# Two mask flags instead of one, branched on ahead of slot 0, with mask pieces and first operands loaded in another order

## The chip, the cores and the metric

One core of a Trainium2 chip. The time is device microseconds of one execution; the median of three runs of the kernel before is 1140.19.

## What is computed

Cross-attention with grouped queries in float32: 8 batches, 256 query rows, 1601 context rows, width 256, 32 heads of 8 columns, 8 key/value heads, so 4 query heads share one. An additive mask of 8 x 256 x 1601 goes onto the scores. After the output projection come the residual and a layer norm.

```python
q = (x @ Wq + bq).reshape(B, 256, 8, 4, 8)        # k and v: (B, 1601, 8, 8)
scores = einsum('bkgld,bksd->bkgls', q, k) / sqrt(8) + mask
out = einsum('bkgls,bksd->bkgld', softmax(scores), v)
y = layernorm(reshape(out) @ Wo + bo + x) * gamma + beta
```

The mask drawn by the inputs is all zeros. The kernel finds this out at run time and then leaves the mask's work out.

## The kernel before, in words

A **pair** is two key/value heads of one batch; there are 32 pairs, 4 in each batch. Each pair has two passes. The **maximum pass** runs over 32 **chunks**: TensorE makes scores with 128 queries in rows and 401 context columns for two PSUM banks (tile PM, two buffers), and VectorE reduces them to row maxima (tile peaks). The **score pass** makes scores the other way round (tile PX, three banks, 52 steps of a pair), now with the negated maximum as three more rows of the operands; ScalarE takes the exponential (tile probs), and TensorE multiplies by the values (tile PO). Q and K are split by subtraction into three bf16 parts each and laid into the operand tiles q_op and k_op by DMAs from SBUF to SBUF (load_slot: twelve for Q, six for K). A **slot** is the stretch in which one pair's score pass runs while the following pairs' chunks run beside it; the order of the steps within a slot is written out by hand (the strings of ORDER), the same in both kernels, and all engines walk the same list.

What comes ahead of slot 0 is the part that matters here. Each engine has its own program, and its DMA issues stand in that program's order:

- SP loads x, the context in four parts and one half of batch 0's mask (load_x, load_mask), then pair 0's operands (load_first; the last K loads of its second head are issued by ScalarE in load_first_k), then those of pairs 1 and 2, then batch 1's x and context, then the transposed mask of batch 0 (load_maskT). Pair 3's operands follow as the first thing of slot 0. GpSimd loads the mask's other half.
- TensorE projects Q, K and V of batch 0 in the order of PROJECTION (L178), turns V by transposes, and then runs the 32 chunks of pair 0 and the first 8 of pair 1 (the lead, first_chunk L543). In between (FIRST_TURN, after three lead chunks) it transposes pair 0's maxima.
- VectorE splits Q and K (split_q, split_k, lines L306 to L313). In these 40 chunks it adds the mask and takes the maximum in one instruction (L870), with an accumulator read behind it; a marker instruction (go) stands before it. In all later chunks it takes a plain reduce (L888), and if there is a mask, TensorE adds it by a matmul with the identity.
- ScalarE evicts the projections, and then scans the whole mask: 16 pieces of 800 KB through five places of the tile probs (scan_load L767, scan L771), each an Abs with a sum. GpSimd adds these over the partitions (raise_flag L1012), and TensorE loads the flag and branches:

```python
            pe.wait_ge(flag_done, 1)
            go(pe)
            any_mask = pe.value_load(flag[0:1, 0:1].bitcast(I32))
            with pe.If(any_mask == 0):
                all_slots(False)
            with pe.Else():
                all_slots(True)
```

The two copies of the slots differ in the mask matmuls alone. Slot 0's first score matmul (L595) also waits for pair 0's maxima: VectorE negates them (L879), GpSimd splits them into three bf16 parts (L973 to L980), TensorE turns them (L577), VectorE copies them (L913), and GpSimd sends them into q_op by two small DMAs (load_max, L991).

Of the kernel before, what the change touches and what calls it, by code (L numbers as in the profile page):

```python
# [60 lines left out]
SCANS = 16  # L61
SCAN = LT * S * B // SCANS
SCAN_RING = 5
# [8 lines left out]


def first_chunk_of(k):

    return k // 16, k // 4 % 4, k // 2 % 2, k % 2
# [84 lines left out]
class Run:  # L161
# [5 lines left out]
    def __init__(self, px, pm):  # L167
        self.px, self.pm, self.e, self.px_use, self.pm_use, self.named = px, pm, 0, {}, {}, {}
# [8 lines left out]

PROJECTION = [("Q", 0), ("Q", 1), ("KV", 0), ("KV", 1), ("KV", 2), ("KV", 3), ("VT", 0), ("VT", 1)]  # L178


def build(nc, xT, xN, ctxT, maskN, maskT, mask_flat, wq, bq, wkv, bkv, wo, bo, gamma, beta, out):
    ctx = ExitStack()
    with ctx:
# [19 lines left out]
        warm = sb("warm", [P, LT])  # L203
# [19 lines left out]
        masked = sb("masked", [P, 2, 2, MB + 1], BF16)  # L223
# [5 lines left out]

        abs_sum = sb("abs_sum", [P, SCANS])  # L230
        abs_copy = sb("abs_copy", [P, SCANS])
        abs_total = sb("abs_total", [P, 1])
        flag = sb("flag", [P, 1])
# [28 lines left out]
        scan_loaded = [sem(f"scan_loaded{t}") for t in range(SCAN_RING)]  # L262
# [18 lines left out]
        flag_done = sem("flag_done")  # L281
# [7 lines left out]
        run = Run(len(PROJECTION), 0)  # L289
        FIRST_LEAD = run.lead  # L290
        run.pm = MCH + FIRST_LEAD
# [65 lines left out]
        def load_first_k(eng, u):  # L357
# [8 lines left out]
        def _(sp):  # L366
# [23 lines left out]
            def load_slot(b, p):  # L390
                for row, qpart, n in TERM_GROUPS:

                    sp.wait_ge(q_split, 4 * b + PART_STEP[qpart])
                    for u in range(2):
                        src = (2 * p + u) * HD
                        for half in range(2):
# [3 lines left out]
                              .then_inc(slot_loaded[p], 16)  # L400
                for row, _, n in reversed(TERM_GROUPS):

                    sp.wait_ge(k_split, 8 * b + 4 + PART_STEP[n - 1])
                    for u in range(2):
                        src = 64 + (2 * p + u) * HD
                        sp.dma_start(k_op[p][TILE * u + row:TILE * u + row + n * HD, :], k_part[src:src + HD, 0:n, :])\
                          .then_inc(slot_loaded[p], 16)

# [11 lines left out]
            def load_first():  # L420

                sp.wait_ge(pads_ready[0], 1)
                for row, qpart, n in TERM_GROUPS:
                    sp.wait_ge(q_split, PART_STEP[qpart])
                    for u in range(2):
                        for half in range(2):
                            a = (half * KVH + u) * HD
# [712 lines left out]
```

## Time and profile before

| what | value |
|---|---|
| median of 3 runs | 1140.19 us (1137.87 to 1141.13) |
| the profiled execution | 1141.85 us |
| its span, first to last instruction | 1139.8 us |
| mean granted TensorE clock | 0.962 |
| busy: TensorE, VectorE, ScalarE, GpSimd | 1084.6, 993.4, 971.5, 259.3 us |

The span is what the trace's times count from and to; the 2 us by which the execution is longer lie outside it. Engines in the rows are PE (TensorE matmuls), PEld (its weight loads), DVE (VectorE), ACT (ScalarE), POOL (GpSimd) and SP; a q behind the name means the engine's sequencer, which issues DMAs. A row of a timeline gives start and length in us, engine, line, operation, the tile written and the tiles read, shapes and a count; in brackets stands the idle time before it and what ended it. Busy time of PE is that of pipelined matmuls with modelled ends.

### The profile page before, as it was taken

What the parts mean: (1) busy time and instruction counts of PE and PEld (TensorE: products, weight loads), DVE (VectorE), ACT (ScalarE), POOL (GpSimd) and SP (SyncE); (2) the same over time, 40 slices, a digit from 0 to 9 for tenths busy, and PEclk for the clock granted to TensorE, in tenths of its full rate; (3) what the DMA queues carried; (4) which work ended last, traced back from release to release, by engine and by line L of the source; (5) the groups of instructions that cost most, each with busy time, mean ns of one, the idle gap of its engine ahead of it and who ended that gap; (6) DMA issues with size and microseconds to landing.
All of it is one profiled execution on the core that took longest, in us unless ns stands there. A gap on an engine that the chain in (4) does not pass through costs nothing.

```text
span 1139.8 us, 27308 instructions
## 1 busy us (share of the span) xinstructions
PE 1084.6 (95%) x10920; PEld 368.7 (32%) x10920; DVE 993.4 (87%) x1216; ACT 971.5 (85%) x1850; POOL 259.3 (23%) x442
## 2 busy tenths in 40 slices
PE   3869999999999999999999999999999999998995
PEld 1112333333333333333333333333333333332332
DVE  5878999989999999989999999999999899999901
ACT  3547899978998889978998889988999789988894
POOL 3000411135101531035101341025211351012000
PEclk8558999999999999999999999999999999999997
DMA  8960024111521024210331024210241113210000
GB/s 287 348 183 2 9 61 119 49 44 19 153 53 44 17 49 124 52 49 15 109 99 43 15 49 124 52 45 18 56 123 49 45 19 87 52 45 20 3 2 11
DMA packets 50161, 78.16 MB, mean 69 GB/s; under 512 B 8616, under 2 KB 42416, under 8 KB 50032
## 3 DMA queue, kind: packets, MB, share of 16 engines
q1 hardware_dynamic: 43304, 55.08, 18.8%
q10 hardware_dynamic: 3528, 14.32, 3.7%
q0 software_dynamic: 3200, 6.98, 1.8%
q8 instruction: 88, 1.44, 0.5%
q14 instruction: 41, 0.34, 0.1%
HBM read 57.71 MB, written 2.10 MB: 52 GB/s over the span
## 4 chain that ended last, share of the span: by engine, by line
PE 85%; DVE 5%; DMA 4%; issue 4%; ACT 2%; ACTq 0%; POOL 0%; POOLq 0%; DVEq 0%
PE PO L603 37%; PE PX L595 19%; PE PM L540 19%; PE PX L523 4%; DVE peaks L888 4%; DMA probs<-in_mask_flat 3%; PE PX L645 1%; PE PX L512 1%; PE PX L624 1%; ACT probs L807 1%; DMA bkv_sb<-in_bkv 1%; PE PX L534 1%; ACT probs L771 1%; PE PM L577 0%; PE PX L635 0%
## 5 line engine op out<-in xcount | busy, mean ns | idle before, releaser
L888 DVE TENSOR_REDUCE peaks<-PM 128x2 f32<-128x802 f32 x984 | 916.8, 986 | 65.6 <-PE PM L540 58.2
L807 ACT ACTIVATE probs<-PX 128x512 f32<-128x512 f32 (+1 forms) x1664 | 886.3, 595 | 66.3 <-PE PX L595 60.3
L603 PE MATMUL PO<-probs,v_op 128*32 128x256 f32 x6656 | 518.1, 391 | 0.2
L540 PE MATMUL PM<-k_op,q_op 48*128 48x401 bf16 x2048 | 378.4, 346 | 26.5 <-DMA k_op<-k_part 11.1
L595 PE MATMUL PX<-q_op,k_op 51*128 51x512 bf16 (+1 forms) x1664 | 348.3, 386 | 7.9 <-POOL flag L1012 7.6
L603 PEld LDWEIGHTS PO<-probs,v_op 128*32 128x32 f32 x6656 | 139.0, 108 | 223.3 <-issue 156.0
L540 PEld LDWEIGHTS PM<-k_op,q_op 48*128 48x128 bf16 x2048 | 102.5, 94 | 271.4 <-DVE peaks L888 109.1
L595 PEld LDWEIGHTS PX<-q_op,k_op 51*128 51x128 bf16 (+1 forms) x1664 | 115.2, 95 | 192.8 <-ACT probs L807 164.8
L1003 POOL TENSOR_TENSOR att<-oq_sb,recip 128x128 f32<-128x128 f32 x32 | 12.8, 400 | 425.3 <-DVE recip L919 425.3
L973 POOL CAST max_part<-neg_max 128x16 bf16<-128x16 f32 x32 | 6.3, 196 | 263.5 <-DVE neg_max L879 263.5
L991 POOL DMA_DIRECT2D q_op<-max_rows x64 | 38.6, 605 | 66.9 <-DVE max_rows L913 66.9
L523 PE MATMUL PX<-ctxT_sb,wkv_sb 128*128 128x400 f32 (+1 forms) x128 | 50.8, 523 | 1.7 <-DMA bkv_sb<-in_bkv 1.7
L870 DVE CUSTOM_DVE_ANT_1 masked<-PM,mask_sb 128x802 bf16<-128x802 f32 x40 | 38.3, 991 | 7.7 <-issue 5.4
L771 ACT ACTIVATE probs<-probs 128x1601 f32<-128x1601 f32 x16 | 24.6, 1538 | 22.9 <-DMA probs<-in_mask_flat 16.6
L919 DVE RECIPROCAL recip<-oq_sb 128x16 f32<-128x16 f32 x32 | 7.8, 244 | 36.7 <-ACT oq_sb L783 36.7
L742 ACT ACTIVATE vk_f<-PX,bkv_sb 128x400 f32<-128x400 f32 (+1 forms) x32 | 19.0, 594 | 19.9 <-PE PX L523 19.9
L523 PEld LDWEIGHTS PX<-ctxT_sb,wkv_sb 128*128 128x128 f32 x128 | 21.9, 189 | 18.5 <-ACT probs L807 4.8
L308 POOL TENSOR_TENSOR vk_f<-vk_f,k_part 64x800 f32<-64x800 f32 (+1 forms) x14 | 23.9, 1706 | 1.1
L512 PE MATMUL PX<-xT_sb,wq_sb 128*64 128x256 f32 x128 | 18.6, 418 | 5.6 <-DMA bq_sb<-in_bq 5.6
L313 POOL TENSOR_TENSOR k_part<-vk_f,k_part 64x800 bf16<-64x800 f32 (+1 forms) x14 | 22.4, 1603 | 1.1
L996 POOL COPY v_op<-v_all 128x208 f32<-128x208 f32 x33 | 13.1, 400 | 33.2 <-issue 25.7
L787 ACT ACTIVATE y_sb<-PX 128x512 f32<-128x512 f32 x7 | 4.2, 597 | 16.5 <-PE PX L645 16.5
(72 smaller groups left out, 333.9 us busy)
## 6 DMA issues: line engine op xcount, KB each, us to landing
probs<-in_mask_flat ACTq DMA_DIRECT2D x16, 800.5 KB, 11.9
ctxT_sb<-in_ctxT SPq DMA_DIRECT2D x24, 400.0 KB, 5.9
maskT_sb<-in_maskT SPq DMA_DIRECT2D x8, 896.0 KB, 6.8
mask_sb<-in_maskN POOLq DMA_DIRECT2D x8, 800.5 KB, 6.5
mask_sb<-in_maskN SPq DMA_DIRECT2D x8, 800.5 KB, 4.5
maskT_sb<-in_maskT SPq DMA_DIRECT2D x8, 640.0 KB
k_op<-k_part SPq DMA_DIRECT2D x63, 75.0 KB
ctxT_sb<-in_ctxT SPq DMA_DIRECT2D x8, 401.0 KB, 8.2
```

The source lines that it names most:

```text
L308: ops.tensor_tensor(src, src, part[:, 0, :], ALU.subtract).then_inc(step, 1)
L313: ops.tensor_tensor(part[:, 2, :], src, part[:, 1, :], ALU.subtract).then_inc(step, 1)
L512: last = nc.tensor.matmul(bank[half * KVH * HD:(half + 1) * KVH * HD, 0:L], lhsT=wq_sb[:, kt, 2 * half + k, :], rhs=xT_sb[:, kt, :], start ...
L523: last = nc.tensor.matmul(bank[:, 0:n], lhsT=wkv_sb[:, kt, :], rhs=ctxT_sb[:, kt, c * MB:c * MB + n], start=kt == 0, stop=kt == KT - 1)
L540: return nc.tensor.matmul(out, lhsT=q_op[p][TILE * u:TILE * u + PAD, col:col + P], rhs=k_op[p][TILE * u:TILE * u + PAD, s0:s0 + MB + 1], s ...
L595: nc.tensor.matmul(bank[0:n, :], lhsT=k_op[p][TILE * u:TILE * u + ROWS, st * P:st * P + n], rhs=q_op[p][TILE * u:TILE * u + ROWS, half * H ...
L603: last = nc.tensor.matmul(PO[32 * j:32 * j + VW, 0:L], lhsT=v_op[p][0:n, st, j % 2, w:w + VW], rhs=probs[0:n, ring, j, a:a + L], start=st ...
L771: nc.scalar.activation(scan_place(n), scan_place(n), ACT.Abs, accum_out=abs_sum[:, n:n + 1])\
L807: nc.scalar.activation(probs[0:n, (ST * p + st) % PRING, half * 2 + u, :], PX[use % 3][0:n, :], ACT.Exp).then_inc(px_taken, 1)
L870: nc.vector.tensor_tensor_reduce(out=masked[:, mod], in0=PM[mod][:, :, 0:MB + 1], in1=twice, scale=1.0, scalar=LOWEST, op0=ALU.add, op1=AL ...
L888: nc.vector.tensor_reduce(peaks[:, pair % 2, :, g, lt, c], PM[mod][:, :, 0:MB + 1], axis=AX.X, op=ALU.max)\
L991: pool.dma_start(q_op[p][TILE * u + PAD:TILE * u + ROWS, :], max_rows[u * n:(u + 1) * n, :])\
```

## The change

Two flags take the place of one. The **first** covers batch 0's mask: ScalarE scans its two halves between the evictions of the projections, TensorE adds the sums over the partitions by a matmul with a column of ones, and ScalarE copies the result into the flag. TensorE branches on it ahead of the first chunk; the chunks then take the form that later chunks have, a plain reduce on VectorE, with mask matmuls in the masked copy alone. The **second** flag covers the other seven batches, in 14 pieces of 800 KB through five buffers of their own; its sum is asked for ahead of lead chunk 3, and the branch stands between lead chunks 5 and 6. GpSimd's all-reduce goes, and so does the instruction behind it.

The order of DMAs changes: ScalarE issues pieces 0 to 3 from among its evictions and no longer the output weights; SP issues the other ten among pair 1's operands, then pair 2's, batch 1's x, the transposed mask once the maximum's rows have landed, pair 3's, and the output weights. Pair 0's Q loads are shared by SP and GpSimd. Its K operand comes in halves of 800 and 801 columns, and the chunks are ordered so that the first 16 use the first half. VectorE fills the four K operands with ones before the splits. From slot 0 on the steps are the same.

```diff
-SCANS = 16
-SCAN = LT * S * B // SCANS
-SCAN_RING = 5
+PIECES = LT * (B - 1)
+PIECE_RING = 5
+LEAD_FLAG, LEAD_FIRST = 3, 6
...
-PROJECTION = [("Q", 0), ("Q", 1), ("KV", 0), ("KV", 1), ("KV", 2), ("KV", 3), ("VT", 0), ("VT", 1)]
...
+PROJECTION = [("Q", 0), ("Q", 1), ("KV", 0), ("KV", 1), ("KV", 2), ("KV", 3), ("FLAG", 0), ("VT", 0), ("VT", 1)]
...
+def first_chunk_of(k):
+    return k // 8 % 2, k // 2 % 4, k // 16 * 2 + k % 2
...
+        early = probs[:].rearrange("p r j l -> p (r j l)")
...
+        def load_piece(eng, i):
+            if i >= PIECE_RING:
+                eng.wait_ge(abs_done, LT + i - PIECE_RING + 1)
+            b, t = 1 + i // LT, i % LT
+            eng.dma_start(pieces[:, i % PIECE_RING, :], maskN[b, t * P:(t + 1) * P, :])\
+                .then_inc(piece_loaded[i % PIECE_RING], 16)
+        def load_first_q(eng, u, loaded):
+            for row, qpart, n in TERM_GROUPS:
+                eng.wait_ge(q_split, PART_STEP[qpart])
+                for half in range(2):
+                    a = (half * KVH + u) * HD
+                    eng.dma_start(q_op[0][TILE * u + row:TILE * u + row + n * HD, half * HALF:(half + 1) * HALF],
+                                  q_part[a:a + HD, qpart:qpart + 1, :].to_broadcast([HD, n, HALF])).then_inc(loaded, 16)
+        def load_first_k(eng, h, which):
+            a, e = ((0, 2 * MB), (2 * MB, S))[h]
             for row, _, n in reversed(TERM_GROUPS):
-                eng.wait_ge(k_split, 4 + PART_STEP[n - 1])
-                eng.dma_start(k_op[0][TILE * u + row:TILE * u + row + n * HD, :], k_part[64 + u * HD:64 + (u + 1) * HD, 0:n, :])\
-                    .then_inc(slot_loaded[0], 16)
+                eng.wait_ge(k_split, 4 * h + PART_STEP[n - 1])
+                for u in which:
+                    eng.dma_start(k_op[0][TILE * u + row:TILE * u + row + n * HD, a:e],
+                                  k_part[64 + u * HD:64 + (u + 1) * HD, 0:n, a:e]).then_inc(first_k_loaded[h], 16)
...
             load_x(0)
             load_mask(0)
-            load_first()
-            for p in range(1, PAIRS - 1):
-                sp.wait_ge(pads_ready[p], 1)
-                load_slot(0, p)
+            sp.wait_ge(pads_ready[0], 1)
+            load_first_q(sp, 0, first_q_loaded)
+            load_first_k(sp, 0, (0, 1))
+            load_first_k(sp, 1, (0,))
+            load_piece(sp, 4)
+            sp.wait_ge(pads_ready[1], 1)
+            load_slot_q(0, 1, TERM_GROUPS[:1])
+            load_piece(sp, 5)
+            load_piece(sp, 6)
+            load_slot_q(0, 1, TERM_GROUPS[1:2])
+            load_piece(sp, 7)
+            load_slot_q(0, 1, TERM_GROUPS[2:])
+            load_piece(sp, 8)
+            load_slot_k(0, 1)
+            for i in range(9, PIECES):
+                load_piece(sp, i)
+            sp.wait_ge(pads_ready[2], 1)
+            load_slot(0, 2)
             load_x(1)
+            sp.wait_ge(max_loaded[0], 32)
             load_maskT(0, 0)
             load_maskT(0, 1)
+            sp.wait_ge(pads_ready[3], 1)
+            load_slot(0, 3)
+            for dst, src in ((wo_sb, wo), (bo_sb, bo), (gamma_sb, gamma), (beta_sb, beta)):
+                sp.dma_start(dst[:], src).then_inc(out_weights_loaded, 16)
+            sp.wait_ge(first_q_loaded, 6 * 16)
+            sp.wait_ge(first_q_pool_loaded, 6 * 16)
+            for h in range(2):
+                sp.wait_ge(first_k_loaded[h], 6 * 16)
+            sp.sem_inc(slot_loaded[0], LOADS)
...
-                if p == 0 and not s.follows:
-                    sp.wait_ge(pads_ready[3], 1)
-                    load_slot(0, 3)
...
+            def first_chunk(k, with_mask):
+                lt, g, c = first_chunk_of(k)
+                w = MB + c // 2
+                if k in (0, MCH // 2):
+                    pe.wait_ge(first_k_loaded[c // 2], 6 * 16)
+                if k == 0:
+                    pe.wait_ge(first_q_loaded, 6 * 16)
...
+                if with_mask and k == 0:
+                    for t in range(LT):
+                        pe.wait_ge(mask_loaded[t], 16)
+                pm_free(k)
+                if with_mask:
+                    for u in range(2):
+                        nc.tensor.matmul(PM[k % 2][:, u, 0:w], lhsT=ident_f[:], rhs=mask_sb[:, lt, c * MB:c * MB + w],
+                                         start=True, stop=False)
+                for u in range(2):
+                    last = peak_product(PM[k % 2][:, u, 0:w], 0, u, lt, g, c, start=not with_mask, w=w)
+                last.then_inc(pm_ready, 1)
+            def sum_over_partitions(n, bank, use):
+                px_free(use)
+                pe.wait_ge(abs_done, n)
+                pe.wait_ge(ones_ready, 1)
+                nc.tensor.matmul(bank[0:1, 0:n], lhsT=ones[:], rhs=abs_sum[:, 0:n], start=True, stop=True)\
+                    .then_inc(px_ready, 1)
...
-            def all_slots(with_mask):
+            def lead_chunk(k, with_mask):
+                use, flag_use = MCH + k, len(PROJECTION)
+                if k == LEAD_FLAG:
+                    sum_over_partitions(LT + PIECES, PX[flag_use % 3], flag_use)
+                if k == FIRST_TURN:
+                    turn_max(0, use % 2, use)
+                peak_chunk(0, 1, k, use % 2, use, with_mask)
+            def first_part(with_mask):
+                for k in range(MCH):
+                    first_chunk(k, with_mask)
+                for k in range(LEAD_FIRST):
+                    lead_chunk(k, with_mask)
+            def second_part(with_mask):
+                if with_mask:
+                    for t in range(LT):
+                        pe.wait_ge(mask_loaded[t], 16)
+                for k in range(LEAD_FIRST, FIRST_LEAD):
+                    lead_chunk(k, with_mask)
                 for s in slots:
                     slot_steps(s, with_mask)
...
+                elif kind == "FLAG":
+                    sum_over_partitions(LT, PX[n % 3], n)
                 else:
                     turn_v(k, PX[n % 3], n, PROJECTION.index(("KV", 3)))
-            for k in range(MCH):
-                first_chunk(0, k, k % 2, k)
-            for k in range(FIRST_LEAD):
-                use = MCH + k
-                if k == FIRST_TURN:
-                    turn_max(0, use % 2, use)
-                first_chunk(1, k, use % 2, use)
-            pe.wait_ge(flag_done, 1)
+            pe.wait_ge(px_taken, PROJECTION.index(("FLAG", 0)) + 1)
             go(pe)
-            any_mask = pe.value_load(flag[0:1, 0:1].bitcast(I32))
+            first_mask = pe.value_load(flag[0:1, 0:1].bitcast(I32))
+            with pe.If(first_mask == 0):
+                first_part(False)
+            with pe.Else():
+                first_part(True)
+            pe.wait_ge(px_taken, len(PROJECTION) + 1)
+            go(pe)
+            any_mask = pe.value_load(flag[0:1, 1:2].bitcast(I32))
             with pe.If(any_mask == 0):
-                all_slots(False)
+                second_part(False)
             with pe.Else():
-                all_slots(True)
+                second_part(True)
...
+            def scan_half(t):
+                act.wait_ge(mask_loaded[t], 16)
+                nc.scalar.activation(early[:, t * S:(t + 1) * S], mask_sb[:, t, :], ACT.Abs,
+                                     accum_out=abs_sum[:, t:t + 1]).then_inc(abs_done, 1)
+            def scan_piece(i):
+                act.wait_ge(piece_loaded[i % PIECE_RING], 16 * (i // PIECE_RING + 1))
+                nc.scalar.activation(pieces[:, i % PIECE_RING, :], pieces[:, i % PIECE_RING, :], ACT.Abs, accum_out=abs_sum[:, LT + i:LT + i + 1])\
                     .then_inc(abs_done, 1)
+            def take_flag(n, k, bank, use):
+                act.wait_ge(px_ready, use + 1)
+                nc.scalar.activation(abs_copy[0:1, 0:n], bank[0:1, 0:n], ACT.Copy, accum_out=flag[0:1, k:k + 1])\
+                    .then_inc(px_taken, 1)
...
-            for dst, src in ((wo_sb, wo), (bo_sb, bo), (gamma_sb, gamma), (beta_sb, beta)):
-                act.dma_start(dst[:], src).then_inc(out_weights_loaded, 16)
...
                 if kind == "Q":
                     take_q(0, k, PX[n % 3], n)
+                    if k == 1:
+                        scan_half(1)
                 elif kind == "KV":
                     take_kv(k, PX[n % 3], n)
-                    if k % 2:
-                        scan_load(k // 2)
+                    if k == 3:
+                        scan_half(0)
+                        load_piece(act, 2)
+                        load_piece(act, 3)
+                    elif k > 0:
+                        load_piece(act, k - 1)
+                elif kind == "FLAG":
+                    take_flag(LT, 0, PX[n % 3], n)
                 else:
                     take_v(0, k, PX[n % 3], n)
-            load_first_k(act, 1)
-            for n in range(2, SCAN_RING):
-                scan_load(n)
-            for n in range(SCANS):
-                scan(n)
-                if n + SCAN_RING < SCANS:
-                    scan_load(n + SCAN_RING)
-            act.wait_ge(abs_done, SCANS)
-            nc.scalar.activation(abs_copy[:], abs_sum[:], ACT.Copy, accum_out=abs_total[:]).then_inc(abs_done, 1)
+            load_first_k(act, 1, (1,))
+            for i in range(PIECES):
+                scan_piece(i)
+            take_flag(LT + PIECES, 1, PX[len(PROJECTION) % 3], len(PROJECTION))
...
-            def first_chunk(p, k, mod, use):
...
+            def first_chunk(k):
+                lt, g, c = first_chunk_of(k)
+                dve.wait_ge(pm_ready, k + 1)
+                nc.vector.tensor_reduce(peaks[:, 0, :, g, lt, c], PM[k % 2][:, :, 0:MB + c // 2], axis=AX.X, op=ALU.max)\
+                    .then_inc(pm_taken, 1)
...
             nc.vector.memset(peaks[:], LOWEST).then_inc(peaks_ready, 1)
+            nc.vector.memset(ones[:], 1.0).then_inc(ones_ready, 1)
+            for p in range(2, PAIRS):
+                pads(p)
             dve.wait_ge(peaks_ready, 1)
             split_q(dve, nc.vector, 0, PROJECTION.index(("Q", 1)))
             for h, c in enumerate((1, 3)):
                 split_k(dve, nc.vector, 0, h, PROJECTION.index(("KV", c)))
-            for p in range(2, PAIRS):
-                pads(p)
             for k in range(MCH):
-                first_chunk(0, k, k % 2, k)
+                first_chunk(k)
+            reduce_pair(0, MCH - 1)
             for k in range(FIRST_LEAD):
                 use = MCH + k
                 if k == FIRST_TURN:
                     turn_rows(use % 2, use)
-                first_chunk(1, k, use % 2, use)
+                peak_chunk(1, k, use % 2, use)
...
-            def raise_flag():
-                pool.wait_ge(abs_done, SCANS + 1)
-                go(pool)
-                nc.gpsimd.partition_all_reduce(flag[:], abs_total[:], P, ADD_ACROSS).then_inc(flag_done, 1)
...
+            pool.wait_ge(pads_ready[0], 1)
+            load_first_q(pool, 1, first_q_pool_loaded)
             pool.wait_ge(px_taken, len(PROJECTION))
             for p in range(PAIRS):
                 place_v(p, p)
             split_max(0, 0)
             load_max(0, 0)
-            raise_flag()
-            nc.gpsimd.tensor_tensor(warm[:], minus_half[:], minus_half[:], ALU.add).then_inc(const_step, 1)
```

## Rows read from the trace of the kernel before

**Rows 1.** The page, part 2: the granted clock in tenths, 40 slices of 28.5 us.

```profile
PEclk8558999999999999999999999999999999999997
```

**Rows 2.** Stretches: length, PE, PEld, DVE, ACT, POOL busy, clock, DMA share, GB/s.

```profile
22.00:29.00 7.00, 0.00 (x0) 0.00 (x0) 2.50 (x2) 3.49 (x5) 0.00 (x0) 0.50 0.89 271
29.00:70.00 41.00, 33.65 (x81) 5.43 (x81) 37.49 (x79) 22.90 (x30) 2.08 (x6) 0.50 1.00 334
70.00:77.80 7.80, 0.27 (x1) 0.00 (x0) 1.28 (x4) 0.00 (x0) 0.40 (x1) 0.50 0.41 122
77.80:93.90 16.10, 15.90 (x88) 3.66 (x90) 11.41 (x12) 10.43 (x20) 0.18 (x1) 0.50 0.13 21
93.90:102.00 8.10, 7.54 (x86) 2.16 (x82) 8.08 (x9) 6.32 (x12) 0.00 (x0) 1.00 0.00 0
```

**Rows 3.** The chain of waits in order of time: start us, us, what.

```profile
16.74 1.00 DVE k_part L313
...
66.14 1.64 ACT probs L771 x2
...
68.16 8.34 issue
```

**Rows 4.** The timeline about the flag: start us, us, engine, line, operation.

```profile
71.33 0.08 DVE L870 DVE_READ_ACCUMULATOR2_ANT peaks<- 128x1 f32 x1
76.50 0.40 POOL L1012 PARTITION_ALL_REDUCE flag<-abs_total  x1 [8.51 <-issue]
...
77.84 0.58 PE L595 MATMUL PX<-q_op,k_op 51*128 51x512 bf16 x1 [7.57 <-POOL flag L1012]
```

**Rows 5.** The timeline of SP's queue: DMA issues.

```profile
3.38 0.48 SPq L375 DMA_DIRECT2D mask_sb<-in_maskN  x1
12.17 8.68 SPq L428 DMA_DIRECT2D q_op<-q_part  x12
20.89 2.46 SPq L361 DMA_DIRECT2D k_op<-k_part  x3
23.45 9.71 SPq L398 DMA_DIRECT2D q_op<-q_part  x12
...
50.90 11.10 SPq L371 DMA_DIRECT2D ctxT_sb<-in_ctxT  x4
```

**Rows 6.** The timeline: ScalarE's piece issues in that time, and PE's first chunks.

```profile
22.01 2.64 ACTq L767 DMA_DIRECT2D probs<-in_mask_flat  x3
...
29.23 1.52 PE L540 MATMUL PM<-k_op,q_op 48*128 48x401 bf16 x4 [11.13 <-DMA k_op<-k_part]
```

**Rows 7.** DMA issues of the whole run: count, KB each, median us to landing.

```profile
q_op<-max_rows POOLq DMA_DIRECT2D x64, 6.0 KB, 2.2
```

**Rows 8.** The timeline of ScalarE: last KV eviction, first scan of a piece.

```profile
16.42 0.60 ACT L742 ACTIVATE vk_f<-PX,bkv_sb 128x401 f32<-128x401 f32 x1 [0.75 <-PE PX L523]
...
24.69 1.54 ACT L771 ACTIVATE probs<-probs 128x1601 f32<-128x1601 f32 x1 [5.95 <-issue]
```

**Rows 9.** DMA issues of the first 30 us; columns as in rows 7.

```profile
mask_sb<-in_maskN SPq DMA_DIRECT2D x1, 800.5 KB, 12.9
```

**Rows 10.** The timeline of VectorE: two masked chunks, then plain reduces.

```profile
41.37 0.99 DVE L870 CUSTOM_DVE_ANT_1 masked<-PM,mask_sb 128x802 bf16<-128x802 f32 x1
...
43.42 0.99 DVE L870 CUSTOM_DVE_ANT_1 masked<-PM,mask_sb 128x802 bf16<-128x802 f32 x1
...
78.80 6.53 DVE L888 TENSOR_REDUCE peaks<-PM 128x2 f32<-128x802 f32 x7 [7.39 <-PE PM L540]
...
93.92 9.18 DVE L888 TENSOR_REDUCE peaks<-PM 128x2 f32<-128x802 f32 x10 [0.46 <-PE PM L540]
```

**Rows 11.** The timeline: pair 0's maximum, and its rows sent by GpSimd.

```profile
62.89 0.22 DVE L879 TENSOR_REDUCE neg_max<-peaks 128x16 f32<-128x64 f32 x1
...
66.72 1.27 POOL L991 DMA_DIRECT2D q_op<-max_rows  x2 [2.35 <-DVE max_rows L913]
```

**Rows 12.** The tile q_op, 60 to 80 us: landing of those two loads.

```profile
DMA to landing us min/median/max: 5.0/5.1/5.3
```

More of the change, by code:

```diff
@@ L228, in build @@
         max_rows = sb("max_rows", [2 * 3 * LT * GROUPS, P], BF16)
[L230 to L233, printed above, removed]
+        pieces = sb("pieces", [P, PIECE_RING, S])
+        ones = sb("ones", [P, 1])
+        abs_sum = sb("abs_sum", [P, LT + PIECES])
+        abs_copy = sb("abs_copy", [P, LT + PIECES])
+        flag = sb("flag", [P, 2])
         probs = sb("probs", [P, PRING, 4, HALF])
@@ L286, in build @@
         LN_STEPS = 10
-        run = Run(len(PROJECTION), 0)
+        run = Run()
         FIRST_LEAD = run.lead
-        run.pm = MCH + FIRST_LEAD
         slots = [Slot(run, pair // PAIRS, pair % PAIRS) for pair in range(PAIRS * B)]
@@ L388, in load_maskT, with load_slot_q @@
                 sp.dma_start(maskT_sb[0:REST, ST - 1, :], maskT[b, (ST - 1) * P:S, :]).then_inc(maskT_loaded[1], 16)
-            def load_slot(b, p):
-                for row, qpart, n in TERM_GROUPS:
+            def load_slot_q(b, p, groups=TERM_GROUPS):
+                for row, qpart, n in groups:
                     sp.wait_ge(q_split, 4 * b + PART_STEP[qpart])
@@ L418, in load_res @@
                 sp.dma_start(xN_sb[:], xN[b].rearrange("(t p) d -> p t d", p=P)).then_inc(res_loaded, 16)
[L420 to L427, printed above, removed]
-                            sp.dma_start(q_op[0][TILE * u + row:TILE * u + row + n * HD, half * HALF:(half + 1) * HALF],
-                                         q_part[a:a + HD, qpart:qpart + 1, :].to_broadcast([HD, n, HALF]))\
-                              .then_inc(slot_loaded[0], 16)
-                load_first_k(sp, 0)
@@ L536, in turn_v, with peak_product @@
                 last.then_inc(px_ready, 1)
-            def peak_product(out, p, u, lt, g, c, start=True):
+            def peak_product(out, p, u, lt, g, c, start=True, w=MB + 1):
                 col, s0 = (g * LT + lt) * P, c * MB
                 return nc.tensor.matmul(out, lhsT=q_op[p][TILE * u:TILE * u + PAD, col:col + P],
-                                        rhs=k_op[p][TILE * u:TILE * u + PAD, s0:s0 + MB + 1], start=start, stop=True)
-            def first_chunk(p, k, mod, use):
-                lt, g, u, half = first_chunk_of(k)
-                if k == 0:
-                    pe.wait_ge(slot_loaded[p], LOADS)
-                pm_free(use)
-                for h in range(2):
-                    last = peak_product(PM[mod][:, h, 0:MB + 1], p, u, lt, g, 2 * half + h)
-                last.then_inc(pm_ready, 1)
+                                        rhs=k_op[p][TILE * u:TILE * u + PAD, s0:s0 + w], start=start, stop=True)
             def peak_chunk(b, p, k, mod, use, with_mask):
```

51 lines of the change are left out of this document (16 added, 35 removed).

## The prediction, made before the change was run

> **What bounds the kernel now.** I read the page first: its slices give TensorE the full clock everywhere but in the opening [rows 1]. The change touches only this opening, so I cut it into stages [rows 2]. From 22 to 29 us TensorE does nothing. From 29 to 70 VectorE is the full engine (37.49 of 41 us), and TensorE only feeds it. From 70 to 77.8 nobody works: PE 0.27, DVE 1.28. From 77.8, slot 0 on, PE is full, for 16.1 us at the low clock and then at the high one. The chain of waits names what releases each stage [rows 3]. It goes through the VectorE split of K, through the scan of the mask (16 ScalarE passes that wait for their DMAs), and through 8.3 us of "issue" to GpSimd's all-reduce of the flag. The reduce itself takes 0.40 us, and the 8.51 us ahead of it belong to no wait that the profile knows; the first score follows at 77.84 [rows 4].
>
> So three things make the opening long: K's operand arrives at 29.23 [rows 6], 40 masked chunks follow at VectorE's pace, and the flag is late. VectorE ends its last chunk at 71.4 and then waits for the flag [rows 4], so the flag decides now; behind it stands the row maximum's way into the Q operand.
>
> **The change, part by part.** All times are of the profiled execution. S is the start of the first score, 77.84 now. From S on, both kernels run the same list of steps, and what S gains the end gains, as long as slot 0 runs as now.
>
> *First operands.* SP now issues twelve Q loads in 8.68 us, 0.72 each, then three K loads, and ends at 23.35 [rows 5]. PE starts when the last K load has landed, at 29.23, so 5.9 us after it. Three 800 KB pieces, issued meanwhile (22.01 to 24.65), share the engines with it [rows 6]. After the change GpSimd issues half the Q loads, and SP has six Q and six half-K loads in front: 12.17 + 12 x 0.72 = 20.8, or 2.5 us earlier. All of K is split in halves today too, the first by 17.7 [rows 3], so the split does not hold them. The landing: with today's lag 20.8 + 5.9 = 26.7; with the 2.2 us that the small load of the maximum's rows takes over the whole run [rows 7] 23.0; and no earlier than today, 29.2, if the four mask pieces that now come before it cost what they can. Pieces 2 and 3 are issued near 19, and at the 334 GB/s of the full stretch [rows 2] two of them (1.6 MB) take 4.8 us from about 20.5. I take 25.0, about where these end: 4.2 us earlier. The other half of K is wanted 16 chunks (15 us) later, which hides it.
>
> *The first flag* must be there by then. ScalarE has one mask half early, and scans it between Q and KV, in 1.64 us as a piece [rows 3]. The first KV eviction slides by about 0.9 us and the third waits for PE as now, so the split starts some 0.2 us later. The other half lands at the latest 12.9 us after its issue at 3.4 [rows 5, 9], with 640 KB less beside it; its scan follows the last KV eviction at 17.0 [rows 8] and ends near 18.7. Sum, copy and V's transposes follow, and from reduce to first score it is 0.9 us today [rows 4]: about 21, four us before K, so it costs nothing. The V evictions come 2.4 us later, and with them place_v and ScalarE's three late K loads; their first needs are slot 0's values and chunk 16. VectorE's last two memsets of K move to its idle opening. The output weights go behind everything on SP; they are needed only in batch 1.
>
> *Chunks.* Two masked ones take 2.05 us (41.37 to 43.42), so 1.025 each. The plain reduce, with no accumulator to read and no marker instruction ahead of it, did seven in 6.53 us at the same low clock, (6.53 - 0.99) / 6 = 0.924, with TensorE doing scores besides [rows 10]. 32 x 0.10 = 3.2 us less. Bounds: nothing, if TensorE's refill (33.65 us for 81 matmuls, [rows 2]) sets the pace; 3.7 at the 0.91 of ten at the high clock, (9.18 - 0.99) / 9 [rows 10]. I take 3.2, the row at this clock. The pair's end T then goes from 62.9 to 55.5.
>
> *From T to S*: 15.0 us today. The all-reduce and its wait go. Next comes the maximum: reduced at T, split on GpSimd, turned, and sent at T + 3.9 [rows 11]. Three shorter chunks make that 3.6, and the second of its two loads 4.3. Landing takes 5.1 us beside bulk loads [rows 12], 2.2 without [rows 7]: T + 9.4 or T + 6.5. SP holds back the transposed mask until these have landed, but not the next batch's x, which by my count of its queue is issued near 57 to 60. So I take T + 9.0, nearer the loaded row. VectorE's eight lead chunks end at T + 7.9, beside it. S = 64.5, so this part gives 6.0 us.
>
> *The second flag* must not be later than that. 14 pieces instead of 16, with five buffers; SP issues pieces 4 to 13 among pair 1's operands, from 5 on each after the scan that frees its buffer. SP's count: 20.8, three K, then 18 operand loads of 0.72 with pieces between, so the last piece goes out near 41, lands near 52 at 2.4 us for each 800 KB, and is scanned by 54. The sum is asked for at lead chunk 3, T + 2.5 = 58. That is four us to spare. At today's pace, (67.78 - 24.69) / 16 = 2.69 us each [rows 3, 8] from 24, it would be 61.7.
>
> Behind the first branch, a taken jump over the masked copy is new, at lead chunk 6. No row shows one. It is nothing if the target is at hand; else a small transfer on demand, 2.2 to 5.1 us by the loads of the maximum. TensorE reaches it near T + 4.5, and the score waits for T + 9 anyway, so in the sum it costs nothing up to about 2 us.
>
> Sum: 4.2 + 3.2 + 6.0 = 13.4 us. The profiled execution took 1141.85 us around a span of 1139.8, 1.7 above the median of 1140.19. Against its own time this is 1128.4; against the median 1126.8, which I give.
>
> **Rivals.**
> 1. *The jump is the new wait.* Lead chunk 5 is issued at T + 4.5; 5.1 us of fetch, 0.9 for the flag and 1.2 for two chunks put the score at T + 11.7, 2.7 us later: 1129.5. For it: the masked copy that is skipped is long. Against: the code behind it may be fetched ahead. The Trainium skill, "Runtime: NRT & Kernel Launch", section "Instruction fetch mechanics", speaks against the change here: a taken branch whose target lies outside the fetched window stalls until that page has come. No run here shows it yet.
> 2. *K is no earlier, or the first flag is the last.* Mask pieces now run ahead of K's packets, and the chunks start at 29.2: 4.2 us less gain, 1131. For it: the lag of 5.9 us under three pieces. Against: the issue is 2.5 us earlier, and half operands are half the bytes.
> 3. *The second flag stays late.* Pieces at today's 2.69 us are scanned at 61.7; then turn, send and landing, about 7.9 us by the steps above: S = 69.6, or 1132. Against: a second queue no longer loads slots beside them.
> 4. *Slower.* The place is SP's queue: with pieces in its ring, an operand load may wait for them to drain, and 24 issues follow the first pieces. Four issues of x took 11.10 us beside such pieces [rows 5], 2.8 each; at that price for all, 23 + 24 x 2.8 puts the last piece at 90, the score near 100, and the kernel at 1162. It turns slower once the last scan is past 73, at 2.1 us an issue. Against: twelve Q loads took 9.71 us, 0.81 each, beside the same pieces [rows 5].
> 5. *The clock.* 88 matmuls took 16.1 us at the low level, 86 took 8.1 at the high one [rows 2]: the low stretch costs 16.1 - 88 x 0.094 = 7.8. If the clock rises as soon as slot 0 starts: 1119. If the low stretch doubles: 1134.6. The new chunks leave TensorE as idle as the old, so I expect neither.
>
> **How the numbers follow.** Forecast 0.60, jump 0.13, K late 0.10, second flag late 0.06, clock 0.05 (both ways), slower 0.03, no change 0.03 (the last scan between 66 and 73, which eats all but 3.4 us). Low end: K at 23.0 (2.0 less), the landing of 2.2 us (2.5 less) and part of the clock's gain: 1119. High end: rivals 1 to 3, two of them partly together: 1134. A measurement of this kernel can tell about 0.3%, 3.4 us, from no change. Faster by more: 0.94, all cases but the last two; within it 0.03; slower 0.03.
>
> **What would show it.** The first peak matmul near 25, released by K's DMA and not by the flag. Chunks at 0.92 us without accumulator reads. No all-reduce. The first score near 64.5, released by the load of the maximum's rows, with 16 us at the low clock behind it. It is wrong if lead chunk 3 waits for a ScalarE scan (rivals 3, 4), if lead chunk 6 comes over 3 us after chunk 5 with VectorE idle (rival 1), if the first chunk is at 29 (rival 2), or if the first score moves by 13 us and the end does not.

## The result, and the profile after

The changed kernel takes 1133.38 us, median of 7 runs (1130.70 to 1135.73), beside 1139.5 for the kernel before (7 runs, 1137.06 to 1141.13): ratio 0.9949 [0.9932, 0.9966], 6.1 us less. The forecast was 13.4 us less. Its profiled execution took 1134.71 us, with a span of 1132.9: 6.9 less than before. The readings below go by that span.

The stretches after, cut at the same events as [rows 2] (columns: stretch, its length, busy time and count of TensorE, its weight loads, VectorE, ScalarE and GpSimd, granted clock, DMA share, GB/s):

```profile
22.00:28.70 6.70, 0.00 (x0) 0.00 (x0) 1.25 (x2) 4.34 (x8) 1.69 (x4) 0.55 1.01 352
28.70:58.10 29.40, 16.82 (x66) 3.43 (x66) 28.80 (x32) 18.71 (x24) 0.00 (x0) 0.50 0.86 301
58.10:63.20 5.10, 2.93 (x13) 0.72 (x13) 4.77 (x8) 0.27 (x2) 2.02 (x6) 0.50 0.91 280
63.20:68.10 4.90, 0.00 (x0) 0.00 (x0) 1.22 (x2) 0.00 (x0) 0.07 (x1) 0.50 0.32 117
68.10:84.00 15.90, 15.37 (x80) 3.08 (x80) 12.31 (x13) 9.57 (x19) 0.00 (x0) 0.50 0.49 132
84.00:102.00 18.00, 17.40 (x195) 5.37 (x193) 17.10 (x21) 14.81 (x28) 1.97 (x6) 1.00 0.14 43
```

The idle stretch ahead of the chunks still ends at 28.7. A second one, 63.2 to 68.1, has TensorE, ScalarE and GpSimd at nothing, or nearly so, VectorE at 1.2 us and the DMA engines at a third: hardly anybody works. The low-clock stretch of slot 0 is about as long as before (15.9 us against 16.1).

The chain of waits after, against [rows 3]; its "issue" piece is the idle stretch just seen:

```profile
18.82 1.00 DVE k_part L316
...
21.05 7.64 DMA k_op<-k_part
28.74 0.54 PE PM L580 x2
29.30 28.87 DVE peaks L946 x32
58.69 2.79 DVE peaks L961 x3
61.71 2.71 DVE peaks L961 x3
64.42 3.71 issue
68.13 0.53 PE PM L580 x2
```

TensorE's timeline there, against [rows 4]:

```profile
60.19 0.21 PE L638 MATMUL PX<-abs_sum,ones 128*1 128x16 f32 x2
60.73 0.27 PE L607 MATMUL PM<-ident_b,max_part 128*48 128x128 bf16 x1 [0.33 <-DVE peaks L961]
60.94 1.12 PE L580 MATMUL PM<-k_op,q_op 48*128 48x401 bf16 x4
62.67 0.52 PE L580 MATMUL PM<-k_op,q_op 48*128 48x401 bf16 x2 [0.61 <-DVE peaks L961]
68.13 0.85 PE L580 MATMUL PM<-k_op,q_op 48*128 48x401 bf16 x4 [4.95 <-issue]
68.77 0.63 PE L654 MATMUL PX<-q_op,k_op 51*128 51x512 bf16 x1
```

The flag's sum (L638) was asked for at 60.19 without a wait. Lead chunk 5 went out at 62.67. Then come 4.95 us for which the profile names no wait, and lead chunks 6 and 7 stand ahead of the first score. Both flags' loads, by the flag's tile:

```profile
L795 PEldq TENSOR_LOAD <-flag x1: 493/493/493, 21.4 to 21.4; - x1
L803 PEldq TENSOR_LOAD <-flag x1: 331/331/331, 67.6 to 67.6; - x1
```

The second flag is loaded at 67.6, at the end of the gap: the gap lies ahead of that load. VectorE's timeline gives the pace of the chunks, T (the start of neg_max), the same gap, seen from VectorE, and two later maxima:

```profile
29.30 28.86 DVE L946 TENSOR_REDUCE peaks<-PM 128x2 f32<-128x800 f32 x32 [6.01 <-PE PM L580]
58.19 0.22 DVE L952 TENSOR_REDUCE neg_max<-peaks 128x16 f32<-128x64 f32 x1
...
68.69 6.62 DVE L961 TENSOR_REDUCE peaks<-PM 128x2 f32<-128x802 f32 x7 [4.27 <-PE PM L580]
...
96.86 0.22 DVE L952 TENSOR_REDUCE neg_max<-peaks 128x16 f32<-128x64 f32 x1
...
1076.88 0.22 DVE L952 TENSOR_REDUCE neg_max<-peaks 128x16 f32<-128x64 f32 x1
```

SP's queue, against [rows 5]; its last row is held until the maximum's rows have landed, so they landed near 67.1:

```profile
12.63 4.44 SPq L376 DMA_DIRECT2D q_op<-q_part  x6
17.11 6.89 SPq L385 DMA_DIRECT2D k_op<-k_part  x9
...
39.45 4.31 SPq L368 DMA_DIRECT2D pieces<-in_maskN  x5
...
57.37 2.43 SPq L395 DMA_DIRECT2D ctxT_sb<-in_ctxT  x4
67.13 0.37 SPq L406 DMA_DIRECT2D maskT_sb<-in_maskT  x1
```

**The account.** K: 29.23 to 28.74, 0.5 us. T: 62.89 to 58.19, so the chunks and their first feed gave 4.7 - 0.5 = 4.2. From T to the first score S: 15.0 to 10.6, which is 4.4. S therefore moved by 9.1, but the span by 6.9: 2.2 us were given back behind S. VectorE's timeline of the kernel before, at pair 1's maximum and at the last one, beside the same two rows above, says where:

```profile
105.59 0.22 DVE L879 TENSOR_REDUCE neg_max<-peaks 128x16 f32<-128x64 f32 x1
...
1085.06 0.22 DVE L879 TENSOR_REDUCE neg_max<-peaks 128x16 f32<-128x64 f32 x1
```

From S to pair 1's maximum it is 28.09 us after and 27.75 before; from there to the last one 980.02 and 979.47; from the last one to the end of the span 56.0 and 54.7. So 0.3, 0.6 and 1.3 us.

The 0.6 stands in every version of the changed kernel below (980.0 to 981.0, against 979.4 to 979.5 in the kernel before and its two versions). Of the 1.3, 0.5 lies behind the issue of the last output, which comes 4.49 us ahead of the end and 3.98 before; it too stands in every version (4.45 to 4.53 against 3.96 to 3.98). The other 0.8 lies in the last transposes and the output projection's eight matmuls, 3.75 us against 3.11. The granted clock falls to 0.50 at 1118.3, ahead of those eight, where before it fell at 1128.2, 0.7 us into them. That part need not be the change's: in before_plain below, a version of the kernel before, it also fell ahead of them, and they took 3.75.

### The profile page after: what moved, and what is told of

It reads as the page before. It is cut to its first block, busy times and chain, and to the rows that moved or that the text cites. A ratio compares the mean times of both kernels' runs of the same rounds, so it can differ in the third digit from the quotient of the medians.

```text
span 1132.9 us, 27248 instructions
## 1 busy us (share of the span) xinstructions
PE 1074.4 (95%) x10924; PEld 368.6 (33%) x10924; DVE 991.4 (88%) x1177; ACT 971.1 (86%) x1852; POOL 261.1 (23%) x446
## 3 DMA queue, kind: packets, MB, share of 16 engines
q10 hardware_dynamic: 1224, 3.75, 1.0%
## 4 chain that ended last, share of the span: by engine, by line
PE 86%; DVE 8%; issue 3%; DMA 1%; ACT 1%; ACTq 0%; POOL 0%; POOLq 0%; DVEq 0%; SPq 0%
PE PO L662 38%; PE PX L654 20%; PE PM L580 19%; PE PX L563 4%; DVE peaks L961 4%; DVE peaks L946 3%; PE PX L704 2%; PE PX L552 1%; PE PX L683 1%; ACT probs L888 1%; DMA bkv_sb<-in_bkv 1%; DMA k_op<-k_part 1%; PE PX L574 1%; PE PM L607 0%; PE PX L694 0%
## 5 line engine op out<-in xcount | busy, mean ns | idle before, releaser
L580 PE MATMUL PM<-k_op,q_op 48*128 48x401 bf16 (+1 forms) x2048 | 364.4, 346 | 34.9 <-DVE peaks L946 12.7
L1078 POOL TENSOR_TENSOR att<-oq_sb,recip 128x128 f32<-128x128 f32 x32 | 12.8, 401 | 425.6 <-DVE recip L992 425.6
L946 DVE TENSOR_REDUCE peaks<-PM 128x2 f32<-128x800 f32 (+1 forms) x32 | 28.9, 984 | 6.0 <-PE PM L580 6.0
L847 ACT ACTIVATE pieces<-pieces 128x1601 f32<-128x1601 f32 x14 | 21.5, 1534 | 10.9 <-DMA pieces<-in_maskN 8.6
L1071 POOL COPY v_op<-v_all 128x208 f32<-128x208 f32 x33 | 11.9, 364 | 31.3 <-issue 25.7
```

What stands on the lines that cost most here:

```text
L580: return nc.tensor.matmul(out, lhsT=q_op[p][TILE * u:TILE * u + PAD, col:col + P], rhs=k_op[p][TILE * u:TILE * u + PAD, s0:s0 + w], start= ...
L946: nc.vector.tensor_reduce(peaks[:, 0, :, g, lt, c], PM[k % 2][:, :, 0:MB + c // 2], axis=AX.X, op=ALU.max)\
```

## The experiments

S is the start of the first score, "low" the time from S until the granted clock is 1.00, "S to max" the time from S to pair 1's maximum. Each ratio is to the kernel before, run on the same chip.

| kernel | median us (runs) | ratio [95%] | first chunk | S | span | low | S to max |
|---|---|---|---|---|---|---|---|
| before | 1139.5 (7) | 1 | 29.23 | 77.84 | 1139.8 | 16.1 | 27.8 |
| changed | 1133.38 (7) | 0.9949 [0.9932, 0.9966] | 28.74 | 68.77 | 1132.9 | 15.3 | 28.1 |
| nested | 1130.82 (4) | 0.9921 [0.9904, 0.9937] | 28.2 | 66.19 | 1129.1 | 12.5 | 26.4 |
| short_jump | 1128.04 (1) | - | 27.8 | 64.94 | 1126.2 | 10.2 | 25.4 |
| long_jump | 1133.5 (1) | - | 28.3 | 67.31 | 1131.6 | 15.3 | 28.1 |
| k_first | 1137.16 (10) | 0.9977 [0.9965, 0.9989] | 22.87 | 71.84 | 1135.4 | 12.8 | 27.0 |
| k_half | 1129.45 (4) | 0.9924 [0.9898, 0.995] | 23.75 | 64.57 | 1126.6 | 10.9 | 26.3 |
| nested_x_late | 1128.22 (4) | 0.9906 [0.9887, 0.9925] | 28.5 | 64.53 | 1126.2 | 9.8 | 25.7 |
| all_four | 1127.06 (4) | 0.9891 [0.9873, 0.9909] | 23.40 | 65.53 | 1127.2 | 10.7 | 25.8 |
| k_half_all | 1123.61 (4) | 0.9863 [0.9846, 0.9881] | 23.60 | 60.04 | 1123.3 | 14.3 | 27.2 |
| k_one_all | 1124.9 (4) | 0.9881 [0.9863, 0.9899] | 22.48 | 61.22 | 1122.6 | 10.4 | 25.6 |
| before_flag_pe | 1134.32 (7) | 0.9954 [0.994, 0.9969] | 28.29 | 72.12 | 1131.7 | 10.7 | 25.6 |
| before_plain | 1137.32 (10) | 0.9985 [0.9974, 0.9997] | 28.16 | 74.06 | 1135.5 | 12.1 | 26.2 |

### The gap after lead chunk 5: is it the jump?

**nested** puts the second branch inside the unmasked copy, so that no jump lies between lead chunks 5 and 6:

```diff
 with pe.If(first_mask == 0):
     first_part(False)
+    pe.wait_ge(px_taken, len(PROJECTION) + 1)
+    go(pe)
+    any_mask = pe.value_load(flag[0:1, 1:2].bitcast(I32))
+    with pe.If(any_mask == 0):
+        second_part(False)
+    with pe.Else():
+        second_part(True)
 with pe.Else():
     first_part(True)
+    second_part(True)
```

> The second branch stands inside the unmasked copy, so that TensorE takes no jump between lead chunks 5 and 6. Theory (the jump over the masked copy is a stall of some 4.4 us): TensorE's 4.95 us of issue there shrink to about 1 (flag load and compare), VectorE does all eight lead chunks without a gap, and the first score is then released by the load of the maximum's rows at T + 9 (67.1 with T at 58.1, where the changed kernel had 68.8 with two chunks still to do). Gain on the changed kernel 3 to 3.5 us: 1129.5 to 1130.5 against 1133.4. Rival (the wait is for the flag or for the maximum, and the jump only stands beside it): the gap stays, and the time stays within 1 us.

TensorE's timeline of nested (its first row is read at the end of this document):

```profile
10.53 7.27 PE L563 MATMUL PX<-ctxT_sb,wkv_sb 128*128 128x400 f32 x16 [1.10 <-DMA bkv_sb<-in_bkv]
...
62.13 0.52 PE L580 MATMUL PM<-k_op,q_op 48*128 48x401 bf16 x2 [0.61 <-DVE peaks L961]
63.03 0.52 PE L580 MATMUL PM<-k_op,q_op 48*128 48x401 bf16 x2 [0.38 <-DVE peaks L961]
63.93 0.52 PE L580 MATMUL PM<-k_op,q_op 48*128 48x401 bf16 x2 [0.38 <-DVE peaks L961]
66.19 0.58 PE L654 MATMUL PX<-q_op,k_op 51*128 51x512 bf16 x1 [1.75 <-DMA q_op<-max_rows]
```

The gap is gone: chunk follows chunk at 0.90 us, VectorE releasing each, and the score waits for the maximum's rows alone. S is 2.6 us earlier (0.5 of it from an earlier first chunk), the median 2.6 us lower, where 3 to 3.5 were expected; the intervals of the two ratios overlap a little, so it is the rows that carry this.

**short_jump** keeps the jump and brings its target near, **long_jump** moves it away. In both only the masked copy changes, which does not run with this mask; in short_jump that copy leaves out all but two chunks:

```diff
 with pe.Else():
-    first_part(True)
+    for k in range(2):                # short_jump
+        first_chunk(k, True)
+    for again in range(3):            # long_jump
+        first_part(True)
```

> The masked copy of the first part is cut to two chunks, which never run with this mask; the jump over it stays, but its target is some 30 instructions on instead of some 500. If only a far target stalls, the gap between lead chunks 5 and 6 falls from 4.95 to about 1 us, as in the run without a jump. If every taken jump stalls, it stays at 4 to 5 us.

> The masked copy of the first part stands three times in a row (none of it runs with this mask), so the jump goes three times as far. If the stall is one fetch on demand, the gap stays at 4 to 6 us. If the fetch has to stream through what is skipped, it grows towards three times, 12 us or more, and the end with it by about 8.

In short_jump lead chunk 6 follows chunk 5 by 0.90 us, as in nested, and S is at 64.94. In long_jump, on TensorE's timeline:

```profile
66.67 0.85 PE L580 MATMUL PM<-k_op,q_op 48*128 48x401 bf16 x4 [3.92 <-issue]
```

A jump to a near target costs nothing that shows; over the masked copy it costs 4 to 5 us, and over three of them no more. So the price is for a target that is not at hand, and not by distance. The trace's DMA records show what comes in the gap: the queue named "instruction" moves one packet (16 KB, taking 1.02 us, from 65.0 in the changed kernel) there, and one in the gap of long_jump; nested and short_jump have none between lead chunk 5 and the score. The Trainium skill, "Runtime: NRT & Kernel Launch", section "Instruction fetch mechanics", says that a taken branch to a target outside the window that was fetched ahead stalls until the page has come. These rows and packets agree with it, and 3.92 and 4.95 us are the price here. What fills the rest of the gap around the packet is open.

### K's arrival

**k_first** issues pieces 0 to 3 behind ScalarE's own K loads, **k_half** only pieces 2 and 3:

```diff
-    load_piece(act, 2)          # both
-    load_piece(act, 3)          # both
-elif k > 0:                     # k_first alone
-    load_piece(act, k - 1)      # k_first alone
...
 load_first_k(act, 1, (1,))
+for i in range(4):              # k_half: for i in (2, 3)
+    load_piece(act, i)
```

> ScalarE issues mask pieces 0 to 3 behind its K loads, so that none of them shares the DMA engines with K's first half; the jump stays. Theory (the pieces hold K: its last load of the first half was issued near 21 and landed at 28.7): the first peak matmul comes at 23.5 to 25. Rival (the K loads are slow by themselves, or the split is what is late): it stays at 27 to 29. What is gained there goes to the second flag in part: the scans then end near 58 to 60 where lead chunk 3 wants them at about 56, so 1 to 4 us gained at the end: 1129.5 to 1132.5.

> The changed kernel with one edit alone: mask pieces 2 and 3 behind ScalarE's K loads, jump and all else as they are. Theory (these two pieces are what held K's first half, and the jump is a cost of its own that adds up with it): first peak matmul at 23.5 to 24.5 instead of 28.7, the second flag's sum about 1 us late at lead chunk 3 (last scan near 56.5, wanted near 55.5), the gap at the jump still 4 to 5 us, so 3 to 4.5 us gained: 1129 to 1130.5 against 1133.4. Rival (the time goes to the flag, as with four pieces moved): 1133 or more.

TensorE's timeline of k_first, from the first chunk to the first score:

```profile
22.87 0.85 PE L580 MATMUL PM<-k_op,q_op 48*128 48x400 bf16 x4 [3.06 <-DMA k_op<-k_part]
...
61.80 0.21 PE L638 MATMUL PX<-abs_sum,ones 128*1 128x16 f32 x2 [7.42 <-issue]
...
71.20 0.85 PE L580 MATMUL PM<-k_op,q_op 48*128 48x401 bf16 x4 [6.77 <-issue]
71.84 0.63 PE L654 MATMUL PX<-q_op,k_op 51*128 51x512 bf16 x1
```

K comes 5.9 us earlier than in the changed kernel, and the score 3.1 us later: the pieces put behind K are late for the second flag, TensorE stands 7.42 us ahead of the sum (the last scan begins at 60.1), the maximum's turn waits behind it, and the gap at the jump is then 6.77, longer than in the others for a reason that no run shows. The expected gain at the end did not come: 1137.16, where 1129.5 to 1132.5 was expected. In k_half the timeline reads:

```profile
23.75 0.85 PE L580 MATMUL PM<-k_op,q_op 48*128 48x400 bf16 x4 [2.25 <-DMA k_op<-k_part]
...
57.21 0.21 PE L638 MATMUL PX<-abs_sum,ones 128*1 128x16 f32 x2 [1.95 <-issue]
...
63.93 0.85 PE L580 MATMUL PM<-k_op,q_op 48*128 48x401 bf16 x4 [4.10 <-issue]
```

Two pieces in front cost K at most 0.9 us against none; four cost 5.9. The chain of waits of the other versions says the same: K's DMA in it takes 7.3 to 8.3 us in all five profiles with four pieces in front, 3.2 and 3.4 with two, and 2.5 to 2.6 with one or none. The sum waits 1.95 us instead of 7.42. What K gains the second flag pays: k_first issues its first four pieces from 22.6 to 24.5, the changed kernel from 15.8 to 19.0.

### The rest of the way, and all of it together

**nested_x_late** is nested with the next batch's x and context held back until the maximum's rows have landed:

```diff
-load_x(1)
 sp.wait_ge(max_loaded[0], 32)
+load_x(1)
```

> The nested branches, and batch 1's x and context issued by SP behind the wait for the maximum's rows instead of ahead of it. Theory (these 1.9 MB are what holds the two small loads of the maximum's rows): the second load lands 2.2 to 2.8 us after its issue instead of 3.9, and the first score, which waits for it alone, comes 1.2 to 1.7 us earlier, near 64.7; 1129 to 1130. Rival (that landing has another cause): no change against the nested run, 1130.8.

The two loads of the rows land after 1.8 us each, against 3.2 and 3.9 in nested and 3.2 and 4.4 in the changed kernel, and S moves from nested's 66.19 to 64.53. VectorE has no gap at lead chunks.

**all_four** adds k_first's order and a later flag to this; **k_half_all** the same with k_half's order; **k_one_all** with piece 0 alone ahead of K:

```diff
-LEAD_FLAG, LEAD_FIRST = 3, 6
+LEAD_FLAG, LEAD_FIRST = 6, 8
```

> Nested branches, x late, the first four mask pieces behind ScalarE's K loads, and the second flag's sum at lead chunk 6 with the branch behind the last lead chunk, so that a late sum does not hold up the turn of the maximum. Theory (one DMA budget ahead of slot 0: K's first half gains what the pieces lose): first peak matmul at 23, T near 52.5, maximum's rows landed near 59.5, but the last piece is scanned only near 61.5 as when the pieces alone were moved, so the flag decides and the first score comes near 63.5, 2.5 us ahead of the nested run: 1127.5 to 1129. Rival (the pieces come earlier too, since nothing waits in front of them): first score near 60.5, 1125.

> As the run with all four edits, but pieces 0 and 1 stay among the projections and only 2 and 3 go behind ScalarE's K loads. Theory (K's first half waits for what mask bytes are queued ahead of it, and the flag for the same bytes later): first peak matmul between 24 and 26.5, last scan near 60 instead of 64, so that the lead chunks run through without a gap on VectorE and the first score comes near 62.5 to 63.5, 1 to 2 us ahead of the others: 1125 to 1127. Rival (pieces 0 and 1 alone hold K as long as four did): first peak matmul at 28, 1128.

> The same with piece 0 alone among the projections and 1, 2 and 3 behind the K loads. By the theory of one DMA budget: first peak matmul at 23 to 24.5, last scan at 61 to 63, flag and lead end about together, within 1 us of the run with two pieces on either side: 1125.5 to 1127.5.

In all_four the last scan ends at 64.08 and TensorE waits 6.34 us for it: the flag is the bound again, and S comes at 65.53, not near the expected 63.5. In k_half_all the last scan ends at 56.5, ahead of the sum at 57.97. Its chain of waits:

```profile
20.21 3.35 DMA k_op<-k_part
23.60 0.54 PE PM L580 x2
24.16 28.87 DVE peaks L946 x32
53.56 2.80 DVE peaks L961 x3
56.57 8.26 DVE peaks L961 x9
```

From 24.16 to 64.83 it is VectorE's chunks, with the maximum's short steps between them. At 1123.61 us its median is the lowest, under the 1125 to 1127 expected: 15.4 us under the kernel before on its chip, 9.8 us under the changed one's median. k_one_all has K 1.1 us earlier still and loses 2.87 us to the flag's sum; the two intervals overlap, so these two are not told apart.

### The kernel before with one part of the change

**before_flag_pe** sums the flag by the matmul with ones and takes GpSimd's all-reduce out, with the instruction behind it; **before_plain** gives the first 40 chunks the plain reduce and leaves the adding of the mask out there:

```diff
-pe.wait_ge(flag_done, 1)                 # before_flag_pe
+nc.tensor.matmul(PX[flag_use % 3][0:1, 0:SCANS], lhsT=ones[:], rhs=abs_sum[:], ...)
+pe.wait_ge(px_taken, flag_use + 1)
...
+nc.vector.tensor_reduce(peaks[:, p, u, g, lt, 2 * half:2 * half + 2],   # before_plain
+                        PM[mod][:, :, 0:MB + 1], axis=AX.X, op=ALU.max)
```

> The kernel before, with one part of the change alone: the single flag is summed by a TensorE matmul with ones and copied by ScalarE, in place of GpSimd's all-reduce. Scans end near 67.8, the flag is there near 69.5, VectorE ends its lead at 71.4 and the maximum's rows land near 72.5: first score at 72.5 to 73.5 instead of 77.8, so 1134.5 to 1135.5 against 1139.4. If something else than the all-reduce held slot 0, the time stays.

> The kernel before, with the plain reduce alone in the 40 first chunks (VectorE no longer adds the mask there, that part of the computation is left out). Chunks at 0.92 to 0.95 us instead of 1.025, T 2.5 to 3.3 us earlier, but the flag still comes at 76.9: no gain at the end, 1138.5 to 1140. If the chunks' pace did set the end, 3 us less: 1136.5.

before_flag_pe gives 4.8 us of the 6.1, with the score released by the maximum's rows (72.12). before_plain gives 1.8 us, where none was expected. GpSimd's timeline of before_plain says why:

```profile
63.94 1.27 POOL L987 DMA_DIRECT2D q_op<-max_rows  x2 [2.30 <-DVE max_rows L909]
72.70 0.40 POOL L1008 PARTITION_ALL_REDUCE flag<-abs_total  x1 [7.49 <-issue]
```

Its scan and sum end at 70.39, later than before (68.1), and yet the reduce runs at 72.70, not 76.50: 2.3 us behind the sum, where before it was 8.4. It stands 7.49 us behind GpSimd's own last issue, and 8.51 in the kernel before [rows 4, 11]. So the scan was not what held it. That GpSimd's previous job did, and through the maximum the pace of the chunks, fits these two profiles; what the 7.5 to 8.5 us are stays open. From the first chunk to T it is 32.0 us here against 33.7 before, and that is about the gain of the medians; S is 3.8 us earlier in this profile because the first chunk also came 1.1 us sooner and the reduce stood 1.0 us less behind GpSimd's issue.

## Why the prediction missed by half

Three steps failed: K's landing was mis-sized, the jump was put at nothing in the sum, and the end did not gain what S gained.

- **K's landing** is the term that was mis-sized: "I take 25.0", 4.2 us, measured 28.74, 0.5 us. The issue was right: the first halves were out by 21.05, for a forecast 20.8. The landing took 7.64 us, more than the lag of 5.9 before, and ended near the upper bound of 29.2. k_half shows that pieces 2 and 3 are the cause (23.75 without them), and k_first that pieces 0 and 1 cost little. Rival 2, at 0.10, is what happened. With the measured lag the sum would have had 26.7; the 25.0 had only an estimate of when two pieces end. Slow KV matmuls (last section) are not the reason: nested_x_late had quick ones, and its K still took 8.3 us to land and its first chunk came at 28.5.
- **The jump** "costs nothing up to about 2 us": measured 4.95 us (rival 1, at 0.13). It ended at S = T + 10.6, against T + 11.7 priced for it and T + 9.0 in the sum. Both rivals came at once, and rival 1 was priced for TensorE alone: VectorE too stood for 4.27 us.
- **T to S** was to give 6.0 and gave 4.4 (15.0 to 10.6); the jump took the other 1.6.
- **"What S gains the end gains"** failed by 2.2 us. Of these, 0.8 is the low clock under the last matmuls, which before_plain has too; 0.6 and 0.5 lie where all versions of the changed kernel have them, and their cause stays open, as does that of the 0.3 up to pair 1's maximum.
- **The chunks**: 3.2 forecast, 28.89 / 32 = 0.903 us each measured, 3.8; with their shorter first feed 4.2.
- **The maximum's rows** landed at T + 8.9, forecast T + 9.0; x beside them was the reason, as nested_x_late shows.
- **The flags**: the first was loaded at 21.4, 7 us ahead of need (forecast 21). The second's last scan ended at 55.96, not 54, and was wanted at 60.19, not 58: no cost, as forecast. The order that gave this was dear to K.
- **Slower**: SP's queue did not back up: the last piece left at 43.8 (rows above).
- **"So the flag decides now"**, by a chain through the scan, was half right: the flag released the first score, but before_plain shows that the scan did not hold the flag. The sum took the all-reduce out whole, so this cost no error there.
- **The split of K** "some 0.2 us later" ended at 19.82 instead of 17.74: the sixteen KV matmuls took 1.7 us longer and began 0.5 later, below.

Together: 13.4 - 3.7 (K) + 1.0 (chunks) - 1.6 (the jump) - 2.2 (given back behind S) = 6.9, the change of the span.

## What to carry to other kernels

A small load that releases the first work should be priced by what stands in the DMA engines when it is issued: here two 800 KB pieces ahead of it cost at most 0.9 us, four 5.9. A branch that is free in the common copy is not free if the common path must jump over a long rare copy; nest what follows into the common arm. And a byte moved behind one deadline moves toward the next: try two or three orders: of four, two, one and no pieces ahead of K, two and one gave the lowest medians here.

## What was not expected of the hardware

The low-clock stretch of slot 0 (granted clock 0.50, 1.2 GHz) lasts 9.8 to 16.1 us in the profiles of the table, for the same list of steps, and the time from S to pair 1's maximum goes with it: stretches of 9.8 to 10.9 us with 25.4 to 26.3, of 14.3 to 16.1 with 27.2 to 28.1, some 0.4 us for each. TensorE had been feeding VectorE's chunks ahead of S in all of them. What sets the length is open. The mean granted clock differs between runs of one kernel too: among the ten of before_plain it was 0.963 in those of 1138.82 and 1139.66 us, and 0.969 in those of 1135.62 and 1137.22.

The sixteen KV matmuls near 11 us took 5.64 us in five profiles (the kernel before and k_half_all among them) and 7.2 to 7.7 in eight others, with and without the change. The granted clock goes with it. In the changed kernel a stretch at 0.50 lies among them, from 12.4 to 15.8: seven matmuls in these 3.4 us, and eight in the 2.7 behind it. One microsecond of each (x3 and x4 count those cut by its edges too):

```profile
14.00:15.00 1.00, 1.00 (x3) 0.44 (x2) 0.52 (x1) 0.02 (x1) 1.00 (x2) 0.50 0.40 65
16.00:17.00 1.00, 1.00 (x4) 0.57 (x3) 0.49 (x1) 0.40 (x1) 1.00 (x2) 1.00 0.50 71
```

In nested it was 7.27 (the first row of its timeline above), and two stretches inside it read:

```profile
11.00:13.50 2.50, 2.50 (x5) 1.18 (x5) 1.89 (x4) 1.86 (x3) 1.25 (x7) 1.00 1.05 416
13.90:17.10 3.20, 3.20 (x11) 1.85 (x10) 1.23 (x2) 1.48 (x3) 2.58 (x4) 1.00 0.50 108
```

Five matmuls in the first 2.50 us, where the kernel before had eight, and eleven in 3.20 behind it, with 1.00 shown for both. But the trace of nested has no clock record ahead of 13.83, so the first 1.00 stands on none, and the pace there is that of a clock at 0.50. The first record, a 1.00, lies at 8.6 to 10.2 us in the five quick profiles and at 13.6 to 14.8 in seven of the slow ones; the eighth is the changed kernel. That the slow seven ran at the low level until then fits their pace, and is not recorded. Why the clock came up later in them is open.
